# Split parts of queries and keys laid out in memory by chunk, slot, dimension, parity and pair

**Profiler page.** One profiled execution on the slowest core, in us unless ns is written; L12 is line 12 of the kernel. 1 busy time (PEld: TensorE's weight loads), 2 busy tenths in 40 slices (PEclk: granted clock), 3 DMA queues, 4 the chain that ended last, 5 costly groups with the idle time before them and its releaser, 6 DMA issues.

```text
span 1144.3 us, 41255 instructions
## 1 busy us (share of the span) xinstructions
PE 1023.5 (89%) x16485; PEld 702.3 (61%) x16485; DVE 800.6 (70%) x2159; ACT 661.2 (58%) x1840; POOL 377.5 (33%) x759
## 2 busy tenths in 40 slices
PE   5999999997898989898999898898999898989883
PEld 3666665555566666665666666666666666666661
DVE  3477856336778687776877786868686777777770
ACT  2111312106686767676776768586767776777561
POOL 5000104014252516161534344352525151625230
PEclk9999999998899899988998999899798888998895
DMA  9320014406675757484857676665757584857621
GB/s 248 98 85 30 30 43 124 105 29 175 142 165 131 177 135 188 110 211 98 199 126 197 144 178 139 171 162 136 169 130 183 125 197 102 210 106 178 120 57 58
DMA packets 141525, 154.72 MB, mean 135 GB/s; under 512 B 31344, under 2 KB 119824, under 8 KB 141080
## 3 DMA queue, kind: packets, MB, share of 16 engines
q1 hardware_dynamic: 140344, 148.20, 54.3%
q0 software_dynamic: 992, 3.90, 1.1%
HBM read 84.05 MB, written 67.60 MB: 133 GB/s over the span
## 4 chain that ended last, share of the span: by engine, by line
PE 72%; issue 9%; DMA 7%; DVE 7%; SPq 3%; POOL 1%; ACT 0%; POOLq 0%; DVEq 0%
PE PS L1298 16%; PE PS L1365 14%; PE PS L1402 11%; PE PS L1386 7%; PE PS L1310 6%; PE PS L1379 5%; PE PS L1347 5%; PE PS L1412 4%; DMA area<-q_parts 4%; DVE S L1148 2%; DMA area<-x 2%; PE PS L1327 2%; DVE area L1127 1%; DVE masked L1159 1%; PE PS L1425 1%
## 5 line engine op out<-in xcount | busy, mean ns | idle before, releaser
L690 POOL TENSOR_TENSOR late<-masked 128x48 f32<-128x48 f32 (+1 forms) x512 | 151.5, 296 | 525.2 <-DVE masked L1159 506.0
L1148 DVE TENSOR_TENSOR S<-PS,bias 128x384 f32<-128x384 f32 (+1 forms) x512 | 282.7, 552 | 6.6 <-PE PS L1365 5.1
L1365 PE MATMUL PS<-area 97*128 97x48 bf16 (+1 forms) x4096 | 258.2, 211 | 31.6 <-issue 12.2
L880 ACT ACTIVATE S<-S 128x384 f32<-128x384 f32 (+1 forms) x512 | 272.0, 544 | 9.8 <-DVE S L1148 7.7
L1138 DVE TENSOR_REDUCE mcol<-PS 128x6 bf16<-128x480 f32 (+2 forms) x288 | 176.1, 611 | 127.5 <-PE PS L1386 127.5
L873 ACT ACTIVATE VT<-PS 128x128 f32<-128x128 f32 x448 | 127.8, 285 | 230.3 <-PE PS L1347 229.8
L1365 PEld LDWEIGHTS PS<-area 97*128 97x128 bf16 x4096 | 185.8, 105 | 80.1 <-DVE S L1148 17.5
L1402 PE MATMUL PS<-S,VT 128*18 128x48 f32 x8192 | 203.9, 219 | 28.6 <-issue 24.6
L1402 PEld LDWEIGHTS PS<-S,VT 128*18 128x18 f32 x8192 | 121.3, 101 | 171.4 <-issue 100.4
L1298 PE MATMUL PS<-padded,wconv 128*128 128x392 f32 x576 | 204.4, 503 | 0.0
L1159 DVE TENSOR_TENSOR masked<-PS,cst 128x96 f32<-128x96 f32 (+1 forms) x512 | 128.6, 251 | 65.2 <-PE PS L1402 64.4
(11 more groups left out here) (85 smaller groups left out, 865.0 us busy)
## 6 DMA issues: line engine op xcount, KB each, us to landing
area<-k_parts SPq DMA_DIRECT2D x32, 1008.0 KB, 9.1
area<-q_parts SPq DMA_DIRECT2D x64, 294.0 KB, 10.3
k_parts<-area SPq DMA_DIRECT2D x32, 504.0 KB, 5.9
q_parts<-area SPq DMA_DIRECT2D x64, 196.0 KB, 3.8
k_parts<-area SPq DMA_DIRECT2D x32, 336.0 KB, 5.2
late<-x_mid SPq DMA_DIRECT2D x18, 392.0 KB, 4.8
out<-area SPq DMA_DIRECT2D x18, 392.0 KB
den<-sums SPq DMA_DIRECT2D x132, 49.0 KB
```

Of the source, the lines that this page charges most:

```text
L690: nc.gpsimd.tensor_tensor(sel[:, c % SEL_RING, :, :, t0:t0 + count], m[:, :, 0], m[:, :, 1], ALU.add).then_inc(s["summed"], 1)
L880: nc.scalar.activation(S[:, n % 4, 0:cols], S[:, n % 4, 0:cols], ACT.Exp).then_inc(s["probs"], 1)
L1148: nc.vector.tensor_tensor(S[:, n % 4, 0:cols], PS[:, SCORE + n % 2, 0:cols], bias[:, at:at + cols], ALU.add).then_inc(s["biased"], 1)
L1365: last = mm(PS[:, SCORE + n % 2, cols * g:cols * (g + 1)], key_rows[a][0:PEAK_ROW + 1, g, key:key + 128], query_rows[a][0:PEAK_ROW + 1, g, ...
```

**Starting point.**

| what | value |
|---|---|
| median of 3 runs | 1148.31 us (1146.44 to 1153.41) |
| the profiled execution | 1146.23 us, span 1144.3 us |
| TensorE busy | 1023.5 us (89%), mean granted clock 0.916 |
| VectorE, ScalarE, GpSimd busy | 800.6, 661.2, 377.5 us |
| chain that ended last | PE 72%, issue 9%, DMA 7% (of it query fills 4%), VectorE 7%, SyncE's queue 3% |
| packets of DMA | 141525, of which 119824 under 2 KB; 154.72 MB |
| hardware queue of DMA | 54.3% of 16 engines' span |
| key fill, 1008 KB, x32 | 9.1 us from issue to landing |
| query fill, 294 KB, x64 | 10.3 us from issue to landing |
| key store 504 KB x32, 336 KB x32 | 5.9 us, 5.2 us |
| query store 196 KB x64 | 3.8 us |
| highest rate in the first 30 us, with rows of 14 KB of the selection tables on their way | 463 GB/s |

**Computes.**

```python
x = x + conv3x3(group_norm(x), W, groups=32)            # x: (16, 28, 28, 128), float32
qkv = group_norm(x) @ w_qkv + b_qkv                      # 16 heads of 8 dimensions
# neighbourhood attention: each position sees the 7 x 7 window around it, clipped at the border
logits = einsum('d,kd->k', q * SCALE, k[window]) + rpb[relative position]
attn = softmax(logits)                                   # over 49 keys
out = sum(attn * v[window])
x = x + out @ w_proj + b_proj
```

**Modification.** The parts lie in memory as (chunk, slot, dimension, parity, pair, n) instead of (parity, slot, dimension, pair, chunk and n), so that each of the 96 stacked rows of a chunk is one run in memory, for queries and keys alike: 96 runs of 10752 B replace 768 of 1344 B in a key fill, and 48 of 6272 B replace 384 of 784 B in a query fill. The stacked rows are ordered by slot, dimension, parity, so a query fill goes to every second partition, and the free order of `query_rows` has the parity ahead of the pair. A store covers one chunk from all 128 partitions, where it covered both chunks from 64: runs of 1344 B instead of 2688 B for keys, and 784 B instead of 1568 B for queries. The list of products is permuted so that the slots of each part can be taken with one slice: 6 query stores for an image instead of 8, and 6 key stores as before. Channels on the partitions are ordered (dimension, parity, pair), with the head masks and the weights to match; the biases of q and k come in 16 loads that ScalarE issues ahead of its first work, instead of 2 by SyncE.

```diff
--- before.py
+++ after.py
@@ -43,9 +43,9 @@
 
 
 
-PAIRS = ((0, 0), (1, 0), (2, 0), (0, 1), (1, 1), (0, 2))
-KEY_SLOTS = (slice(0, 3), slice(3, 5), slice(5, 6))
-QUERY_SLOTS = ((slice(0, 4, 3), slice(5, 6)), (slice(1, 5, 3),), (slice(2, 3),))
+PAIRS = ((0, 1), (0, 0), (0, 2), (2, 0), (1, 1), (1, 0))
+KEY_SLOTS = (slice(0, 3), slice(4, 6), slice(3, 4))
+QUERY_SLOTS = (slice(1, 6, 2), slice(0, 5, 4), slice(2, 3))
 HEAD_ROWS = len(PAIRS) * HEAD_DIM
 PEAK_ROW = 2 * HEAD_ROWS
 HEAD_PAIRS = HEADS // 2
@@ -182,7 +182,7 @@
     p = np.arange(128)
     c[:, C_ID:C_ID + 128] = np.eye(128)
     c[:, C_GROUP:C_GROUP + 128] = p[:, None] // NORM_GROUP == p[None] // NORM_GROUP
-    c[:, C_HEAD:C_HEAD + HEADS] = (2 * (p % HEAD_PAIRS) + p // 64)[:, None] == np.arange(HEADS)[None]
+    c[:, C_HEAD:C_HEAD + HEADS] = (p % HEADS)[:, None] == np.arange(HEADS)[None]
     own = np.where(p % 32 < GROUP_DIMS, p % 32 // HEAD_DIM, p % 32 - GROUP_DIMS)
     c[:, C_OUT:C_OUT + GROUP_HEADS] = own[:, None] == np.arange(GROUP_HEADS)[None]
     for a in range(2):
@@ -221,8 +221,8 @@
 
 
     x_mid = nc.dram_tensor("x_mid", (IMAGES, CH, POS), F32, kind="Internal").ap()
-    q_parts = nc.dram_tensor("q_parts", (2, 2, len(PAIRS), HEAD_DIM, HEAD_PAIRS, 2 * CHUNK_Q), BF16, kind="Internal").ap()
-    k_parts = nc.dram_tensor("k_parts", (2, 2, len(PAIRS), HEAD_DIM, HEAD_PAIRS, 2 * CHUNK_KEYS), BF16, kind="Internal").ap()
+    q_parts = nc.dram_tensor("q_parts", (2, 2, len(PAIRS), HEAD_DIM, 2, HEAD_PAIRS, CHUNK_Q), BF16, kind="Internal").ap()
+    k_parts = nc.dram_tensor("k_parts", (2, 2, len(PAIRS), HEAD_DIM, 2, HEAD_PAIRS, CHUNK_KEYS), BF16, kind="Internal").ap()
     sums = nc.dram_tensor("sums", (2, 8, 2 * CHUNK_Q), F32, kind="Internal").ap()
 
     ctx = ExitStack()
@@ -286,7 +286,7 @@
 
         KP, QP = HEAD_PAIRS * CHUNK_KEYS // 2, HEAD_PAIRS * CHUNK_Q
         key_rows = [part(0, i * KP, KP, BF16).rearrange("p (g k) -> p g k", g=HEAD_PAIRS) for i in range(2)]
-        query_rows = [part(0, 2 * KP + i * QP, QP, BF16).rearrange("p (g h q t) -> p g h q t", g=HEAD_PAIRS, h=2, q=PATCH)
+        query_rows = [part(0, 2 * KP + i * QP, QP, BF16).rearrange("p (h g q t) -> p h g q t", g=HEAD_PAIRS, h=2, q=PATCH)
                       for i in range(2)]
         ot = part(0, 2 * (KP + QP), PIECES * CH)[0:PIECE].rearrange("p (k c) -> p k c", k=PIECES)
 
@@ -332,7 +332,7 @@
         ident, group = cst[:, C_ID:C_ID + 128], cst[:, C_GROUP:C_GROUP + 128]
         MEAN, RSTD = 0, 1
         INITS, SPACES, WEIGHTS = 10, 5, 3
-        SMALL_LOADS, POOL_LOADS = 16 * 5, 16 * (GROUPS + 2 + 1)
+        SMALL_LOADS, POOL_LOADS = 16 * (3 + 2 * HEAD_DIM), 16 * (GROUPS + 2 + 1)
         MISC_FIRST, CHUNKS = 8, 2 * IMAGES
         block = ctx.enter_context(nc.Block())
 
@@ -459,10 +459,8 @@
             for b in range(X_RING):
                 sp.dma_start(xin[b], x[b].rearrange("(k p) c -> p k c", p=PIECE)).then_inc(s[f"xin_in{b}"], 16)
             sp.dma_start(wqkv[:, :], w_qkv).then_inc(s["loaded"], 16)
-            for k in range(3):
-                order = "(g l d o) -> l d g o" if k < 2 else "(l d g o) -> l d g o"
-                sp.dma_start(bqkv[:, k:k + 1], b_qkv[CH * k:CH * (k + 1)].rearrange(order, l=2, d=HEAD_DIM, o=1),
-                             allow_slow_non_contiguous=True).then_inc(s["loaded"], 16)
+            sp.dma_start(bqkv[:, VAL:VAL + 1], b_qkv[CH * VAL:CH * (VAL + 1)].rearrange("(p o) -> p o", o=1)
+                         ).then_inc(s["loaded"], 16)
             sp.dma_start(bproj[:, :], b_proj.rearrange("(p o) -> p o", o=1)).then_inc(s["loaded"], 16)
 
             def load_image(i):
@@ -492,16 +490,15 @@
 
             def store_part(to, slots, src, done):
 
-                for l in range(2):
-                    for slot in slots:
-                        dst = to[l, slot].rearrange("s d g n -> (d g) s n")
-                        rows = src[64 * l:64 * l + 64, :].unsqueeze(1).broadcast_to([64, dst.shape[1], src.shape[1]])
-                        sp.dma_start(dst, rows).then_inc(s[done], 16)
+                for a in range(2):
+                    dst = to[a, slots].rearrange("s d l g n -> (d l g) s n")
+                    rows = src[:, dst.shape[2] * a:dst.shape[2] * (a + 1)].unsqueeze(1).broadcast_to(list(dst.shape))
+                    sp.dma_start(dst, rows).then_inc(s[done], 16)
 
             def store_keys(i, part):
 
                 wait_part(i, part, "k")
-                store_part(k_parts[i % 2], KEY_SLOTS[part:part + 1], (k1[i % 2], k23[0], k23[1])[part], "k_stored")
+                store_part(k_parts[i % 2], KEY_SLOTS[part], (k1[i % 2], k23[0], k23[1])[part], "k_stored")
 
             def store_queries(i, part):
 
@@ -511,10 +508,10 @@
             def fill_queries(c):
 
                 if c % 2 == 0:
-                    wait(sp, "q_stored", 128 * (c // 2 + 1))
+                    wait(sp, "q_stored", 96 * (c // 2 + 1))
                 for l in range(2):
-                    sp.dma_start(query_rows[c % 2][HEAD_ROWS * l:HEAD_ROWS * (l + 1), :, l, :, :].rearrange("r g q t -> r g (q t)"),
-                                 q_parts[c // 2 % 2, l].rearrange("s d g (a n) -> a (s d) g n", a=2)[c % 2]
+                    sp.dma_start(query_rows[c % 2][l:PEAK_ROW:2, l, :, :, :].rearrange("r g q t -> r (g q t)"),
+                                 q_parts[c // 2 % 2, c % 2, :, :, l].rearrange("s d g n -> (s d) (g n)")
                                  ).then_inc(s[f"rows_in{c % 2}"], 16)
 
             def fill_keys(c):
@@ -522,8 +519,8 @@
                     wait(sp, "scores", TILES * (c - 1))
                 if c % 2 == 0:
                     wait(sp, "k_stored", 96 * (c // 2 + 1))
-                sp.dma_start(key_rows[c % 2][0:PEAK_ROW],
-                             k_parts[c // 2 % 2].rearrange("l s d g (a n) -> a (l s d) g n", a=2)[c % 2]
+                sp.dma_start(key_rows[c % 2][0:PEAK_ROW].rearrange("r g k -> r (g k)"),
+                             k_parts[c // 2 % 2, c % 2].rearrange("s d l g n -> (s d l) (g n)")
                              ).then_inc(s[f"rows_in{c % 2}"], 16)
 
             def move_maxima(c, third):
@@ -531,7 +528,7 @@
 
                 banks, patches, done = MAXIMA[third]
                 wait(sp, "peak_out", c * CHUNK_BANKS + banks)
-                row = query_rows[c % 2][PEAK_ROW:PEAK_ROW + 1].rearrange("o g h q t -> o (g h q) t")
+                row = query_rows[c % 2][PEAK_ROW:PEAK_ROW + 1].rearrange("o h g q t -> o (h g q) t")
                 sp.dma_start(row[:, :, patches], mcol[:, patches]).then_inc(s[done], 16)
 
             def collect_denominators(c):
@@ -768,6 +765,11 @@
                 act.wait_ge(s["sqrt_in"], k + 1)
                 nc.scalar.activation(small[:, 4, :], small[:, 3, :], ACT.Sqrt).then_inc(s["sqrt_out"], 1)
 
+            for which in range(2):
+                of = b_qkv[CH * which:CH * (which + 1)].rearrange("(g l d o) -> d l g o", l=2, d=HEAD_DIM, o=1)
+                for d in range(HEAD_DIM):
+                    act.dma_start(bqkv[HEADS * d:HEADS * (d + 1), which:which + 1], of[d], allow_slow_non_contiguous=True
+                                  ).then_inc(s["loaded"], 16)
             for i in range(X_RING):
                 keep_input(i)
             root(0)
@@ -775,7 +777,7 @@
             nc.scalar.mul(bqkv[:, 0:1], bqkv[:, 0:1], SCALE).then_inc(s["weights"], 1)
 
             for which in range(2):
-                nc.scalar.activation(wqk[:, which, :].rearrange("p (l d g) -> p l d g", l=2, d=HEAD_DIM),
+                nc.scalar.activation(wqk[:, which, :].rearrange("p (d l g) -> p l d g", l=2, d=HEAD_DIM),
                                      wqkv[:, CH * which:CH * (which + 1)].rearrange("p (g l d) -> p l d g", l=2, d=HEAD_DIM),
                                      ACT.Copy).then_inc(s["weights"], 1)
 
@@ -1104,8 +1106,9 @@
                 if k >= 8:
                     dve.wait_ge(s["turned"], k - 7)
                 at = bias_at(a, OUTER_KINDS[r])
-                nc.vector.tensor_copy(biasb[k % 8], bias[:, at:at + HEADS * PATCH * 3].rearrange(
-                    "p (q t) -> p q t", t=3)[:, :, j0]).then_inc(s["rounded"], 1)
+                rows = bias[:, at:at + HEADS * PATCH * 3].rearrange("p (g h q t) -> p g h q t", g=HEAD_PAIRS, h=2, t=3)
+                nc.vector.tensor_copy(biasb[k % 8].rearrange("p (h g q) -> p g h q", g=HEAD_PAIRS, h=2), rows[:, :, :, :, j0]
+                                      ).then_inc(s["rounded"], 1)
 
             def place_patches(k):
                 r, (a, j, col) = PATCH_SOURCES[k]
@@ -1363,7 +1366,7 @@
                 cols = 2 * PATCH * count
                 for g in range(HEAD_PAIRS):
                     last = mm(PS[:, SCORE + n % 2, cols * g:cols * (g + 1)], key_rows[a][0:PEAK_ROW + 1, g, key:key + 128],
-                              query_rows[a][0:PEAK_ROW + 1, g, :, :, t0:t0 + count], start=True, stop=True)
```

(1 more changed line is left out.)

**After the run.** Run time went down by 3.0%.

| | before | after |
|---|---|---|
| median | 1150.86 us (4 runs, 1146.44 to 1157.33) | 1109.19 us (4 runs, 1106.07 to 1121.86) |
| ratio of the runs | | 0.9698, 95% interval 0.9641 to 0.9755 |
| profiled execution, span | 1144.3 us | 1107.1 us |
| TensorE busy / idle (span less busy) | 1023.5 / 120.8 us | 993.6 / 113.5 us |
| mean granted clock of TensorE | 0.916 | 0.949 |

A forecast was written before the change was run, and what follows sets the result against it. The prediction took TensorE to bound the kernel, busy 1023.5 of 1144.3 us. From 1148 us it took 10 for earlier fills and added 1 for bias loads: 1139 us, 8 times in 10 between 1126 and 1151.

The forecast's parts named there:

- The 100.4 us of issue idle ahead of the weight loads stay as they are: TensorE's idle time called issue, ahead of its weight loads: 100.4 us, claimed to be left unchanged.
- TensorE waits for a query fill at four boundaries only, 7.8 us, and some 10 us of this and the issue behind it go: At four boundaries, 7.8 us of waits plus about 1 us of issue each, some 12 us; about 10 saved.
- Long runs move 400 GB/s and bring the landing 3 us forward: Key and query fills in long runs: 1.6 MB at 400 GB/s in about 4 us, landing some 3 us sooner.
- Two store issues fewer bring the late fills forward by 1.3 us: Queue feeding the late fills: two store issues fewer per image, 0.6 to 0.8 us each, up to 1.3 us earlier issue.
- Twice the runs of half the length make the stores dearer: Stores to the split parts: twice as many runs of half the length, but nothing on the chain waits for their end.
- The bias loads cost 1 us at most: Sixteen small loads issued by ScalarE at the start: hidden before the x tiles land, or costing 1 us.
- The way to the other side, stores that crowd the small transfers: Doubled store runs delay gathers and maxima moves, 0.5 us at 32 boundaries: 1160 us; slower by over 1% given 0.08.

**Why the forecast was wrong.**

It foretold 1139 us, 10 us less than before, from long fill runs that land 3 us sooner at four boundaries. The kernel took 1109 us, a ratio of 0.9698. The direction was right; the size, the cause of the faster fills and the way from there to the time were not. That the sign came out right is in part luck, as the length of the runs, from which it was argued, turned out to be worth nothing measurable.

**The main cause.** The stacked rows of the two head parities are interleaved, so that a query fill goes to every second of 96 partitions instead of to 48 adjacent ones. This makes the fills faster at the same run length. The kernel before with only this order of rows took 1112.5 us, a ratio of 0.9692 (0.9653 to 0.9731), with runs of 784 B down from 83 to 59 ns each and the last query byte of the late fills (those that the second chunk of each image issues) landing 10.1 us after the key fill's issue instead of 11.5. The reverse holds too: two kernels with the layout and stores of the change, short fill runs and equal issues, that differ in the order of the rows alone, took 1108.6 us with the rows spread and 1153.1 us with them blocked.

**How faster fills become 3%.** TensorE's instructions come by DMA too, in one packet of 16 KB for every 256 of them, and the fills hold these packets up. In the kernel before, such a packet started 1.1 us behind the beginning of the block before it where no fill was in flight, and 4.0 us where one was. TensorE then ran out of instructions at 21 places, 40.8 us in all. All of them stand where a new block begins, 193 past a multiple of 256 in the count of its instructions, and each gap ended 1.2 to 2.1 us behind the end of the packet. After the change the delay is 2.5 us, and there are 9 such gaps with 13.3 us. The wait for the fills themselves, directly ahead of the first score matmul of a chunk, is the smaller part: 7.3 us before and 3.8 after. Most of the loss is not the idle time itself. At 308.8 us TensorE waited 3.45 us before the change, and the 5.7 us behind it ran at a granted clock of 0.52, so nearly all at the lower of the two levels, 1.2 instead of 2.4 GHz; with a wait of 1.31 us there the clock stayed at 1.00. Over the run the time at the lower level fell from 193.8 to 116.0 us, and TensorE's busy time by 29.9 us for the same matmuls, of 37.2 us by which the span fell. Its idle time fell by 7 us only (120.8 to 113.5), as what was saved came back in part as other waits: for VectorE's scores 20.4 us instead of 11.4, and ahead of the maxima's matmuls 22.4 instead of 15.4.

That the time hangs on when the fills are on their way was shown by moving them. In the kernel before, late fills issued ahead of the denominators' spreading, 5.2 us sooner, took 1.4% off (1130.9 us) with layout, runs and bytes untouched, and the gaps at instruction blocks fell from 40.8 to 17.3 us. In the changed kernel, late fills issued behind the four gathers of the denominators instead of ahead of them gave the whole gain back (1143.1 us), here by the other wait: 39.0 us directly ahead of first score matmuls instead of 3.8. No run held up or sped up the instruction packets alone, so this part of the chain is read from the traces of ten kernels and not shown by an experiment.

**Step by step.**

- *The 100.4 us of issue idle ahead of the weight loads stay as they are.* This was the step that failed. They were put down as untouched without a look at what ends them, and fell to 72.5 us. For the matmuls of the same line the wait fell from 24.6 to 10.0 us. Behind the label stood the late instruction packets (2.91 us at 419.1, 3.45 at 308.8), which the faster fills let through sooner.
- *No term for the clock.* The sum took idle microseconds at face value. The clock was in the page (0.916 on the mean, 1.00 until the first chunk), and no term asked what brought it down. It was the largest term: the 29.9 us of busy time.
- *TensorE waits for a query fill at four boundaries only, 7.8 us, and some 10 us of this and the issue behind it go.* The waits were read rightly and fell to 4.2 us, so they gave 3.6 us.
- *Long runs move 400 GB/s and bring the landing 3 us forward.* They move about 265 GB/s: 10752 B in a mean of 646 ns and 6272 B in 383 ns on each of 16 DMA engines. The late fills landed 1.9 us sooner, of which the long runs gave 0.6. With short runs put back into the changed kernel the ratio was 0.9712 (0.9645 to 0.9780), so the length of the runs, the point that the whole sum rested on, is worth nothing that these intervals resolve.
- *Two store issues fewer bring the late fills forward by 1.3 us.* They did not: the kernel before with only these two issues gone had a ratio of 0.9995 (0.9967 to 1.0022), and its late fills went out 9.9 us behind the reciprocal that precedes them, where they had gone out at 9.8. In the changed kernel it is 10.2 us.
- *Twice the runs of half the length make the stores dearer.* They got cheaper: 157 us of engine time instead of 186 for the same bytes (packet times added up, over 16 engines). A store from 128 partitions took 62 ns for 1344 B and 40 ns for 784 B. With each store cut into two of 64 partitions the same runs took 78 and 48 ns.
- *The bias loads cost 1 us at most.* The statistics matmul ahead of the first chunk starts 1.4 us later (261.3 instead of 259.9 us), so this was about right in size; that the loads are what delays it was not tested.
- *The way to the other side, stores that crowd the small transfers,* did not come about: DMA was 47.2% busy instead of 54.3%.

The Trainium skill, in "SBUF — State Buffer", section "Door 1: The DMA port swizzle (why `[64,N]` ≈ `[32,N]`)", says that the rate of a DMA depends on how many of 16 SBUF ports its partitions reach, and that partitions 0 to 63 reach only the 8 even ones. By its formula the 48 rows from partition 0 reach 8 ports, the 48 from partition 48 reach 12, and every second of 96 reaches all 16. The runs agree with its order in all three cases: queries, 83 or 72 ns on 48 adjacent partitions and 58 to 60 on every second of 96; keys in two issues, 115 against 88 to 90 ns; stores, 78 against 62 ns from 64 and from 128 partitions. The two halves of a blocked fill differ as well: of the query packets of the kernel with short runs and blocked rows, the earlier half, so mostly those for partitions 0 to 47, took 81 ns and the later half 64 ns, against 58 and 57 with the rows spread. The runs do not show the factor of 1.7 that its table has at 1 MiB for 64 against 128 partitions (196 and 328 GB/s): the gain in rate is 20 to 40%. That ports are the mechanism is the page's account; the runs show the effect of the destination partitions, and not what lies beneath.

**What stays open.** Issuing the late fills ahead of the denominators' spreading brought them out some 5 us sooner, but gave only half of the gain of the change; gaps ahead of the maxima's matmuls grew meanwhile (15.4 to 23.4 us, with 6.2 us at a second place). They grew in the changed kernel too, and 10 of the 18 stretches at the lower clock that are left from 290 us on to 60 us from the end (44 of 75 us) set in around them. What ends these gaps was not tested. Whether long runs and the new stores add anything once the rows are spread is below what was resolved: the ratios 0.9692 (rows spread alone), 0.9712 (the change with short runs) and 0.9698 (the change) are the same within their intervals.

**What to carry to other kernels.**

When a DMA touches fewer than 128 partitions, choose which ones: the same rows spread over twice the range took 20 to 30% less per run, and reordering them costs nothing if both operands of the contraction are reordered alike. When the page shows a mean clock below 1, list the gaps of TensorE and the clock right behind each before summing up waits: the wait of 3.45 us at 308.8 us was followed by 5.7 us at about half speed, which cost nearly 3 us more. A gap called "issue" in the midst of a group of matmuls in which the program waits for nothing can be TensorE out of instructions: count its instructions up to such gaps, and compare the ends of the gaps with the packets of the instruction queue. Traffic that nobody waits for can then still cost time, by what it holds up.

**What the runs showed of the hardware.**

- A DMA with 48 adjacent partitions at its SBUF end is slower than one with every second of 96: 83 against 59 ns per run of 784 B, 115 against 88 for 1344 B. A store of 128 partitions is faster per run than one of 64, 62 against 78 ns.
- Between 1344 B and 10752 B the length of a run changes little: 96 ns and 683 ns in the late key fills are 14.0 and 15.7 B per ns. Between 784 B and 6272 B, both on every second partition, it is 13.1 and 16.3 B per ns.
- TensorE's instructions come in DMA packets of 16 KB, one for about every 256 instructions (131 packets, 33779 instructions). In the ten traces, from 290 us on, no block began sooner than 1.2 us behind the end of its packet. With fills in flight the packet started 4.0 us behind the beginning of the block before on the mean, against 1.1 us without, and TensorE stood still for up to 3.45 us (both in the kernel before).
- TensorE's clock fell around gaps of 0.9 to 3.5 us with the engine busy on both sides: before the change around 20 of the 21 gaps at instruction blocks, after it around 2 of 9, which were shorter (1.5 us on the mean against 1.9). The stretches at the lower level took 3.4 to 10.2 us.
